# Taps of five of eight channel blocks summed by accumulating DMAs, with a six-row ring and fewer GpSimd drives, in a scan and expert kernel

**Profile.** One profiled execution on the slowest core, in us unless ns is written; L12 is line 12 of the kernel. 1 busy time (PEld: TensorE's weight loads), 2 busy tenths in 40 slices (PEclk: granted clock), 3 DMA queues, 4 the chain that ended last, 5 costly groups with the idle time before them and its releaser, 6 DMA issues.

```text
span 2003.5 us, 25091 instructions
## 1 busy us (share of the span) xinstructions
PE 1794.9 (90%) x9090; PEld 1172.4 (59%) x9090; DVE 1720.6 (86%) x1332; ACT 1336.0 (67%) x1926; POOL 1642.7 (82%) x508
## 2 busy tenths in 40 slices
PE   8778888887789899898899899899899999998999
PEld 3346666665555555555555555565677777765554
DVE  3699999999899999998899999998899999994111
ACT  3486667666577777766677777766877777773332
POOL 0298999987999999999999999999899999996100
PEclk9898999889789999999899999999999999999999
DMA  4655665686686677697776777697777777776100
GB/s 155 220 200 204 205 210 204 211 305 246 234 296 207 239 243 248 215 330 267 259 220 221 245 236 240 213 335 249 221 240 240 241 241 241 241 251 221 51 32 32
DMA packets 121691, 446.17 MB, mean 223 GB/s; under 512 B 10592, under 2 KB 43616, under 8 KB 88800
## 3 DMA queue, kind: packets, MB, share of 16 engines
q1 hardware_dynamic: 114800, 419.93, 59.8%
q0 software_dynamic: 6768, 24.64, 6.3%
HBM read 381.62 MB, written 62.91 MB: 222 GB/s over the span
## 4 chain that ended last, share of the span: by engine, by line
PE 39%; DVE 27%; issue 14%; POOL 12%; ACT 5%; DMA 3%; DVEq 0%; SPq 0%; POOLq 0%; ACTq 0%
DVE state L1323 16%; PE bank_a L665 10%; POOL prod L1461 9%; PE y_ps L606 9%; DVE row L1305 7%; PE row L600 3%; PE bank_b L665 3%; DVE conv L1297 3%; PE row L687 3%; PE row L563 2%; PE bank_b L520 2%; POOL drive_rows L1453 2%; DMA yy_d<-yy 2%; ACT decay L1018 2%; PE bank_a L676 1%
## 5 line engine op out<-in xcount | busy, mean ns | idle before, releaser
L1461 POOL TENSOR_TENSOR prod<-state,c_rows 128x2048 f32<-128x2048 f32 x256 | 1168.6, 4571 | 121.9 <-DVE state L1323 71.5
L1323 DVE TENSOR_TENSOR_SCAN state<-decay,row 128x1024 f32<-128x1024 f32 x365 | 830.3, 2283 | 23.0 <-POOL prod L1461 7.8
L606 PEld LDWEIGHTS y_ps<-ident,prod 128*128 128x128 f32 x4096 | 488.3, 146 | 293.8 <-issue 153.7
L606 PE MATMUL y_ps<-ident,prod 128*128 128x128 f32 x4096 | 559.1, 283 | 89.0 <-POOL prod L1461 88.7
L1018 ACT ACTIVATE decay<-delta,a 128x1024 f32<-128x1024 f32 x365 | 411.6, 1140 | 54.0 <-DVE state L1323 53.4
L1305 DVE TENSOR_TENSOR row<-du,row 128x1024 f32<-128x1024 f32 x301 | 364.3, 1210 | 28.2 <-PE row L563 28.0
L665 PE MATMUL bank_a<-w_o,xnT 128*128 128x512 f32 x816 | 380.8, 596 | 7.0 <-ACT sums L1085 7.0
L1453 POOL TENSOR_TENSOR drive_rows<-du,b_rows 128x1024 f32<-128x1024 f32 x147 | 355.3, 2417 | 6.9 <-DMA b_rows<-bc_d 6.9
L1323 DVE TENSOR_TENSOR_SCAN state<-row,drive_rows 128x1024 f32<-128x1024 f32 x147 | 334.1, 2272 | 11.4 <-POOL prod L1461 7.9
L1018 ACT ACTIVATE row<-delta,a 128x1024 f32<-128x1024 f32 x147 | 164.2, 1117 | 205.4 <-DVE state L1323 205.3
L563 PE MATMUL row<-parts,sel 96*128 96x512 bf16 x602 | 188.0, 394 | 70.1 <-DVE state L1323 63.8
(11 more groups left out here) (162 smaller groups left out, 1913.5 us busy)
## 6 DMA issues: line engine op xcount, KB each, us to landing
c_rows<-bc_d SPq DMA_DIRECT2D x256, 1024.0 KB, 5.8
xrow<-in_x SPq DMA_DIRECT2D x32, 512.0 KB, 8.2
skip<-u_d SPq DMA_DIRECT2D x32, 512.0 KB, 8.1
yy_d<-yy SPq DMA_DIRECT2D x32, 512.0 KB, 9.8
u_d<-conv SPq DMA_DIRECT2D x24, 512.0 KB, 7.5
ctx<-u_d SPq DMA_DIRECT2D x48, 256.0 KB, 6.8
x<-in_x SPq DMA_DIRECT2D x24, 512.0 KB, 10.6
x<-yy_d POOLq DMA_DIRECT2D x24, 512.0 KB, 9.6
```

The source lines that it names most:

```text
L606: last = nc.tensor.matmul(y_ps[:, i * P:(i + 1) * P], source[:, i * P:(i + 1) * P], ident[:, :], start=(first and i % (H // P) == 0), stop ...
L1323: nc.vector.tensor_tensor_scan(state[:, q % STATES, :], factor, term, 0.0, ALU.mult, ALU.add).then_inc(scan_done, 1)
L1461: nc.gpsimd.tensor_tensor(prod[:, i:i + 2, :], state[:, i:i + 2, :], c_rows[:, i:i + 2, :], ALU.mult).then_inc(prod_ready, 1)
```

**Old kernel.**

| | before |
|---|---|
| median of 3 runs | 2007.42 us (2005.49 to 2011.07) |
| profiled execution, its own time | 2005.32 us |
| span of that execution | 2003.5 us |
| TensorE (PE) busy | 1794.9 us, 90% |
| VectorE (DVE) busy | 1720.6 us, 86% |
| GpSimd (POOL) busy | 1642.7 us, 82% |
| ScalarE (ACT) busy | 1336.0 us, 67% |
| mean DMA rate | 223 GB/s |

**Reference program.**

```python
x1 = einsum('ed,bld->bel', in_proj_w, ctx)
xc = causal_conv(x1, conv_w)                  # 4 taps, each channel by itself
u = silu(xc + conv_b)
x_dbl = einsum('ke,bel->bkl', x_proj_w, u)    # dt_lo (32), Bm (16), Cm (16)
delta = softplus(dt_proj_w @ dt_lo + dt_proj_b)
state = state * exp(delta * A) + (delta * u) * Bm     # 16 states, 1024 steps in order
y = sum over the states of state * Cm
x = x + swap((y + D * u) * silu(layernorm(x)))
y = layernorm(x) @ W_base + b_base
x = x + y + sum of the two best experts' (h @ B_w) * gate
```

**Patch.** In the projection of batches two to four, the channel blocks 0, 2, 3, 4 and 6 of each batch no longer have their taps added by VectorE. ScalarE writes four scaled copies of the projected half, one for each tap: into the conv slot, into yy, into conv slot 3 and into xn. Two accumulating DMAs, issued by GpSimd, then sum them: the first adds yy and xn, shifted by one step, to the conv slot and to slot 3; the second adds slot 3, shifted by two steps, to the conv slot. Blocks 1, 5 and 7 keep VectorE's taps.

The ring of C rows has six rows in place of four, so three pairs of rows are held. GpSimd's drives have one buffer in place of two. The batches two and three take B rows 1, 3, 7, 10 and 13 on GpSimd, where before they took 1, 3, 6, 8, 11 and 14, and 8 only in blocks with more than one half to project. The first block of batch one has one row fewer too. The other rows are driven by way of TensorE and VectorE.

To make place, the parts of B are kept once and copied by ScalarE at each batch's start, w_x shares conv slot 3 and is loaded again for each batch, and the row sum and the squares of the expert layer are taken in two halves with sums as their output. The diff, cut to its core:

```diff
 LATE = 9
+FROM_PARTS = 3
 FIRST_SPLITS = 6
 FIRST_TAIL = NBLK - LATE
-RING, DECAYS, STATES, PRODS, DRIVES = 4, 3, 4, 4, 2
+RING, DECAYS, STATES, PRODS, DRIVES = 6, 3, 4, 4, 1
 
 
 
@@ -41,8 +42,10 @@
     return 12 if n == 13 and 11 not in ON_POOL[E] else DECAY_AT[n]
 
 
-FRONT = [[(0, 0), (0, 1), (1, 0)], [(1, 1), (2, 0), (2, 1)], [(3, 0), (3, 1)], [(4, 0), (4, 1), (5, 0)],
-         [(5, 1), (6, 0), (6, 1)], [(7, 0), (7, 1)], [], []]
+FRONT = [[(0, 0), (0, 1), (1, 0)], [(2, 0), (2, 1), (1, 1)], [(3, 0), (3, 1)], [(4, 0), (4, 1), (5, 0)],
+         [(6, 0), (6, 1), (5, 1)], [(7, 0), (7, 1)], [], []]
+FINISH = [(), (0,), (1, 2), (3,), (4,), (5, 6, 7), (), ()]
+SCALED = (0, 2, 3, 4, 6)
 
 
 def front_halves():
@@ -91,10 +94,19 @@
 
 
 
-COMPLETE = [[U for U, h in (HALVES[E - 1][2:] if E else []) + HALVES[E][:2] if h == 1] for E in range(NBLK)]
-
-
-B_ROWS = (1, 3, 6, 8, 11, 14)
+COMPLETE = [[(E // NE + 1) * NE + c for c in FINISH[E % NE]] if E // NE + 1 < B else [] for E in range(NBLK)]
+
+
+
+
+TAP_INDEX, S_HALF_INDEX = ({u: i for i, u in enumerate(u for row in HALVES for u in row if (u[0] % NE in SCALED) == scaled)}
+                           for scaled in (False, True))
+S_AT = [next((row[1][0] for row in [HALVES[E]] if len(row) > 1 and row[1] in S_HALF_INDEX), None) for E in range(NBLK)]
+S_BEFORE = [sum(U is not None for U in S_AT[:E]) for E in range(NBLK + 1)]
+
+
+KEPT = 5
+B_ROWS = [(1, 3, 6, 11, 14), (1, 3, 7, 10, 13), (1, 3, 7, 10, 13), (1, 3, 6, 11, 14)]
 
 
 
...
@@ -152,21 +164,22 @@
 
 
         w_in = sb("w_in", [P, 2, NK, P])
-        w_x = sb("w_x", [P, NE, P])
         w_bdt = sb("w_bdt", [P, DI])
         ch = sb("ch", [P, NE, NC + 2])
         ctx = sb("ctx", [P, NK, L])
-        conv = sb("conv", [P, 2, L])
+        conv = sb("conv", [P, 4, L])
+        w_x = conv[:, 3, :].rearrange("p (k c) -> p k c", c=P)
         xd = sb("xd", [P, L])
-        parts = sb("parts", [96, 2, L], BF16)
+        parts = sb("parts", [96, L], BF16)
+        new_parts = conv[0:96, 0, :].bitcast(BF16)[:, 0:L]
         xrow = sb("xrow", [P, L])
-        gsum, gmean, gsq, glnvar, grstd, gbias = (sb(n, [P, 1]) for n in ("gsum", "gmean", "gsq", "glnvar", "grstd", "gbias"))
+        gstats = sb("gstats", [P, 6])
+        gsum, gmean, gsq, glnvar, grstd, gbias = (gstats[:, i:i + 1] for i in range(6))
 
         a = sb("a", [P, NE, DS + 1])
-        bT = sb("bT", [P, NE, 2 * DS])
         sel = sb("sel", [96, DS], BF16)
         c_rows = sb("c_rows", [P, RING, L])
-        b_rows = sb("b_rows", [P, len(B_ROWS), L])
+        b_rows = sb("b_rows", [P, KEPT, L])
         drive_rows = sb("drive_rows", [P, DRIVES, L])
         delta = sb("delta", [P, 2, L])
...
         w_o = sb("w_o", [P, NE, DI])
         w_ra = sb("w_ra", [P, NE, NH + NEX])
         ident = sb("ident", [P, P])
...
                 rows = bc_d[b, DS + n:DS + n + 2, :].rearrange("(o n) l -> o (n l)", o=1)
-                sp.dma_start(c_rows[:, s:s + 2, :].rearrange("p n l -> p (n l)"), rows.to_broadcast([P, 2 * L])).then_inc(c_in[k % 2], 16)
+                sp.dma_start(c_rows[:, s:s + 2, :].rearrange("p n l -> p (n l)"), rows.to_broadcast([P, 2 * L])).then_inc(c_in[k % (RING // 2)], 16)
 
             def load_b(b, i):
 
                 sp.wait_ge(bc_out, 16 * (b + 1))
-                if (b * NE, B_ROWS[i]) not in P_INDEX:
+                n = B_ROWS[b][i]
+                if (b * NE, n) not in P_INDEX:
                     return
-                last = max([0] + [P_INDEX[s] + 1 for s in P_STEPS if s[0] < b * NE and s[1] == B_ROWS[i]])
+                last = max([0] + [P_INDEX[s] + 1 for s in P_STEPS if s[0] < b * NE and s[1] == B_ROWS[s[0] // NE][i]])
                 after(sp, pool_drive, last)
-                sp.dma_start(b_rows[:, i, :], bc_d[b, B_ROWS[i]:B_ROWS[i] + 1, :].to_broadcast([P, L])).then_inc(b_in[i], 16)
+                sp.dma_start(b_rows[:, i, :], bc_d[b, n:n + 1, :].to_broadcast([P, L])).then_inc(b_in[i], 16)
 
             def store_yy(E):
...
@@ -461,6 +487,9 @@
                     if 7 <= m <= 10:
                         for s in range(NE + 2 * (m - 7), NE + 2 * (m - 7) + 2):
                             load_us(b + 1, s)
+                if r == NE - 3 and m == 6 and b + 1 < B:
+                    sp.wait_ge(taps_summed, 16 * S_BEFORE[E])
+                    sp.dma_start(w_x[:, :, :], t_in["w_x"]).then_inc(w_x_in, 16)
                 if r == NE - 1 and m == 5 and b + 2 < B:
                     for k in range(NK):
...
@@ -558,9 +590,12 @@
                     pe.wait_ge(first_split, FIRST_SPLITS)
                 elif n == 0 and E % NE == 0:
                     pe.wait_ge(split_done, E // NE)
+                source = new_parts if E and E % NE == 0 and n < FROM_PARTS else parts
+                if E and E % NE == 0 and n >= FROM_PARTS:
+                    pe.wait_ge(parts_moved, E // NE)
                 after(pe, scan_done, q - 1)
                 for h in range(2):
-                    last = nc.tensor.matmul(row[n % 2][:, half(h)], sel[:, n:n + 1].to_broadcast([96, P]), parts[:, E // NE % 2, half(h)], start=True, stop=True)
+                    last = nc.tensor.matmul(row[n % 2][:, half(h)], sel[:, n:n + 1].to_broadcast([96, P]), source[:, half(h)], start=True, stop=True)
                 last.then_inc(b_ready, 1)
 
             def turn_b(b, bank):
@@ -905,6 +940,34 @@
                     last.then_inc(delta_ready, 1)
 
 
+            def scaled_taps(E, i, backs):
+
+                U, h = HALVES[E][i]
+                c, x, scaled = U % NE, front_bank(E, i), (conv[:, U % 3, :], yy, conv[:, 3, :], xn)
+                for back in backs:
+                    to, tap = scaled[back][:, half(h)], ch[:, c, NC - 1 - back:NC - back]
+                    if back == 0:
+                        act.wait_ge(x_ready, HALF_INDEX[U, h] + 1)
+                        if h == 0 and U >= NE + 3:
+                            act.wait_ge(*stored(U - 3))
+                        if h == 0 and U % 3 == 0:
+                            new_parts_free(E // NE)
+                        nc.scalar.activation(to, x[:, :], ACT.Identity, bias=ch[:, c, NC:NC + 1], scale=tap)
+                    elif back == 2:
+                        if h == 0:
+                            act.wait_ge(u_used, NE)
+                            after(act, us_used, E // NE * 2 * NE)
+                            after(act, taps_summed, 16 * S_BEFORE[E])
+                        nc.scalar.activation(to, x[:, :], ACT.Copy, scale=tap)
+                    elif back == 3:
+                        if h == 0:
+                            after(act, xn_turned, 2 * (E - LATE + 1))
+                        nc.scalar.activation(to, x[:, :], ACT.Copy, scale=tap)
+                    else:
+                        if h == 0:
+                            after(act, yy_out, 16 * E)
+                        nc.scalar.activation(to, x[:, :], ACT.Copy, scale=tap).then_inc(x_taken, 1)
+
             def begin_conv(E, i):
 
...
             def finish_u(U):
 
                 if U >= NE:
-                    act.wait_ge(conv_done, HALF_INDEX[U, 1] + 1)
-                    u = conv[:, U % 2, :]
+                    if U in S_AT:
+                        act.wait_ge(taps_summed, 16 * (S_BEFORE[S_AT.index(U)] + 1))
+                    else:
+                        act.wait_ge(conv_done, TAP_INDEX[U, 1] + 1)
+                    u = conv[:, U % 3, :]
                 else:
                     act.wait_ge(first_done, U + 1)
                     u = decay[:, U % DECAYS, :]
...
-                nc.scalar.activation(parts[64:96, b % 2, :], xd[64:96, :], ACT.Copy).then_inc(split_done, 1)
-
+                nc.scalar.activation(new_parts[64:96, :], xd[64:96, :], ACT.Copy).then_inc(split_done, 1)
+
+
+            def move_parts(b):
+
+                act.wait_ge(split_done, b)
+                act.wait_ge(b_ready, R_BEFORE[b * NE])
+                nc.scalar.activation(parts[:, :], new_parts[:, :], ACT.Copy).then_inc(parts_moved, 1)
+
+            def new_parts_free(b):
+
+                if b:
+                    act.wait_ge(b_ready, R_INDEX[b * NE, FROM_PARTS - 1] + 1)
 
...
@@ -1029,22 +1111,42 @@
                     act.wait_ge(x1_ready, 16 * (j + 1))
                 else:
                     act.wait_ge(x1_tail, 2 * (j - FIRST_TAIL))
+                after(act, nmean_ready, j)
+                if j <= FIRST_TAIL:
+                    after(act, sum_out, 16 * (j - 1))
+                    for h in range(2):
+                        nc.scalar.activation(sums[:, H:], x1_place(j)[:, half(h)], ACT.Copy, accum_out=rowsums[:, h:h + 1]).then_inc(rowsums_ready, 1)
+                        act.wait_ge(rowsums_ready, 2 * j + h + 1)
+                    nc.scalar.activation(nfirst[:, :], rowsums[:, 0:1], ACT.Copy, scale=-1.0 / DI).then_inc(nfirst_ready, 1)
+                    act.wait_ge(nfirst_ready, j + 1)
+                    after(act, xn_ready, j)
```

(94 more changed lines are left out.)

89 lines of the change are left out of this document (51 added, 38 removed).

**Predicted.** VectorE and GpSimd together, TensorE close behind, were taken to hold the middle batches; two thirds of 26 us there (17) and a quarter of batch one's 22 us (6) make 23 us off 2007: 1984 us, range 1966 to 2008.

**After the run.** Run time stayed within half a per cent, down by 0.18%.

The changed kernel takes 2004.59 us (median of 20 runs, 2000.35 to 2006.92), the kernel before, run beside it, 2007.59 us (20 runs, 2003.18 to 2011.59). The ratio of the two is 0.9982, with a 95% interval of 0.9975 to 0.9989: a gain of 3 to 4 us, clear of the noise, and about a seventh of what was forecast.

The account below looks back on a forecast made before the run.

Parts of the forecast that it names:

- VectorE and GpSimd together hold the middle batches: From 1030 to 1530 us, VectorE and GpSimd were said to bind, busy 480 and 476 of 500 us, TensorE 460.
- VectorE loses 67 us of taps and gains 15 us of drives: VectorE, batches one to three: 15 blocks of six taps leave, 67 us; twelve drives come in batches two and three, 15 us.
- Batch one gains 6 us: Batch one: VectorE has 22 us less to do, of which a quarter, 6 us, was counted as gain.
- ScalarE gains about 3 us for each of 15 blocks and has room: ScalarE, in the 15 blocks with moved taps: about 3 us more work each, with room for it.
- The middle gains 17 us: Batches two and three: some 26 us less work and waiting, of which two thirds, 17 us, was counted as gain.
- The deeper ring takes away most of the 18 us of waits for C rows: GpSimd in the middle batches: the deeper ring should remove most of the 18 us in which it waited for C rows.
- The strongest way to the other side: GpSimd waits at the second accumulating DMA for the first: 3 us in each of 15 blocks, 2029 us; chance of slower 0.14.

**Why the prediction was wrong in size.**

The prediction was 1984 us, 23 us below the kernel before. The change gave 3 to 4 us. The direction was right.

**The main cause.** Moving the taps has a price on GpSimd and ScalarE that took back nearly all that the relief of VectorE and the deeper ring gave. With both of these costs cut out of the changed kernel (the accumulating DMAs replaced by one-column writes, ScalarE's copies for three taps made 32 columns wide) it took 1980.3 us, 28 us less than before (ratio 0.9861). In the changed kernel these two costs are there and take 24 of the 28 us. Cut one at a time they gave 11 us (DMAs) and 7 us (copies). In the traces 17 us of what came back with both cuts lie in batch one. The 28 us are near the 23 us of the forecast, but that is in part luck: against the kernel before, 10.7 us of them lie in batch one (6 forecast), 9.6 in batches two and three (17 forecast) and 3.8 in batch four (none forecast).

**"VectorE and GpSimd together hold the middle batches."** Right for load that is added to the kernel before, and not enough for load that is taken away. With the taps moved and all else as before, so that GpSimd has the DMA issues and keeps its drives, the kernel took 2036.1 us, and with everything but the taps, so that VectorE has the new drives and keeps its taps, 2031.7 us. But with the DMA issues taken out of the changed kernel, about 20 us of GpSimd's work in batches two and three, these took 905.0 us, where the changed kernel takes 903.1. After the change GpSimd no longer holds them.

**"VectorE loses 67 us of taps and gains 15 us of drives."** Right in kind: 90 tap instructions fewer and 13 drives more. In size it was 44 us and not 52, because the lengths of neighbouring records overlap by about 0.08 us: in the kernel before a tap of 0.75 us is followed by the next instruction after 0.67.

**"Batch one gains 6 us."** This is the step that failed worst: it lost 6.6. The sum charged GpSimd's issues to the middle batches alone and took its idle time in batch one (busy 395 of 470 us) as room for them. Without the DMAs batch one took 422.0 us, which is the forecast gain, 6.5 us against 428.5, and with them 435.1. With the DMAs issued but thinned to a sixteenth of their bytes it stayed at 435.5, so it is the issue and not the traffic. The price of an issue was right, 1.07 us forecast and 1.0 us measured as busy time, but two of them, 2 us, made each of four blocks 3.3 us longer. Behind an issue the results of GpSimd come later. VectorE waits for a drive and for a product, TensorE waits for the product too and goes on at a lower granted clock (0.71 and not 1.00 of full speed), and VectorE then waits for TensorE's sum y_ps ahead of its next scan: 4.60 us of waits at the start of block 3, against 1.19 without the DMAs. The Trainium skill, GPSIMD Engine Reference, section "When to use GPSIMD", says that for a DMA issued there a pair of GpSimd's own cores writes the descriptors; the trace agrees as far as it goes, as the drive behind an issue was there 3.60 us after the issue began with the full DMA and 3.64 us with the thin one. In the Trainium skill, DMA: Bandwidth & Descriptors, section "SWDGE vs HWDGE vs iDMA", accumulating element by element in a DMA is tied to GpSimd's path; no run here tried another.

**"ScalarE gains about 3 us for each of 15 blocks and has room."** The size was short and the conclusion wrong. It is 69 us busier, not 45. The taps themselves account for 37 us, the difference to the kernel with everything but the taps (1405.0 to 1367.7). The other 32 us come from what the estimate left out, the row sums and squares of the expert layer in halves among them. And room on the average (it is idle 100 us in batch two) is not room where the copies stand. In block 2 of batch one they stand in order ahead of decays, the softplus, three table loads and the silus, 15 us of the path, and ScalarE's share of the chain went from 5% to 13%. With the copies narrow, which saves about 0.40 us in each of 90 (0.28 for 0.68), the kernel took 7 us less.

**"The middle gains 17 us."** It gained 2.3 in the traces. Of what is missing, 7.3 us came back with the accumulating DMAs and the wide copies both cut. Most of the rest is a term that the sum carried as an average. The blocks with index 5 keep VectorE's taps (block 7 of the next batch) and have one drive more on VectorE; they went from 54.4 to 58.0 us in both batches, and blocks 6 from 53.3 and 53.1 to 54.5 and 54.2, nearly 10 us together. These blocks show it with everything but the taps as well (blocks 5: 57.9 and 58.3 us) and not with the taps alone (55.0 and 55.0), so the cause is on the side of the drives and not of the taps. Two drive buffers in place of one left them at 57.3 and 57.7, so it is not the buffer. VectorE is busy 55.2 us of these 58.0, where it had 53.7 of 54.4. Blocks 6 have as many drives on GpSimd as before and still lengthen, so the number alone doesn't explain it. Whether it is the number of rows on GpSimd or their new order (1, 3, 7, 10, 13) was not tried.

**"The deeper ring takes away most of the 18 us of waits for C rows."** Right: all of it went. In time it showed only as part of the whole: 23.4 us of waits at the drives came with the single buffer, and putting the second buffer back moved them to the products and gave 4 us.

**The strongest way to the other side** was GpSimd standing at the second accumulating DMA until the first had landed, at 3 us for each block. It never stood there: 0.3 us in 15 issues. The 3 us a block came true in four blocks of batch one, by the issues themselves.

**What stays open** is what holds batches two and three once all this is removed. With the DMAs and the wide copies cut they are 9.6 us shorter than before, and VectorE still idles 25 and 31 us in them. TensorE's part of the chain rose from 88 and 109 us to 173 and 182 us with the change. But leaving out half of its expert products in the changed kernel shortened batch two by 1 us only and made batch three 2 us longer, with the granted clock down from 0.98 to 0.94. That is no proof either way, since TensorE ran slower with the cut.

**What to carry to other kernels.**

Where engines hand small pieces round in a ring, idle time is not room: an instruction put in front of one on which the ring waits costs more than its own length, here 3.3 us for 2 us. Price the receiving engines of a move at the place where the new work stands in their queues, in every stage, also where the engine that is relieved is the bound and they are not. And when a load is shifted between two full engines, do the sum block by block: an average hid that some blocks got a drive and kept their taps.

**What the hardware showed that was not expected.**

- Less matmul work made both kernels slower. With 8 of 16 expert matmuls left out beside each of 23 blocks, the changed kernel went from a ratio of 0.9982 to 1.0033 and the kernel before from 1 to 1.0089. TensorE's granted clock over the profiled execution was 0.931 and 0.923, where the changed kernel had 0.958 and the kernel before 0.963. TensorE stood more often at the lower of its two levels (1.2 and 2.4 GHz), and it had idled more: 70 us of batch two in the changed kernel with the cut, where it had 44. The Trainium skill, TensorE: Matmul & The Clock Gate, section "What's actually happening", says that the throttled state is the default and activity releases it; the traces agree, 0.98 to 0.94 in the same stretch of batch two.
- The time that an accumulating DMA from SBUF to SBUF takes to land made no block longer here. With a sixteenth of the bytes every block of batch one but the first was equal to 0.1 us, though the DMA engines' mean share in that batch went from 0.75 to 0.65.
- Behind such an issue GpSimd starts its next instruction early and finishes it late. Drives written as 3.18 us are followed by the next start after 2.34 us, and the mean of a drive in batches one to three is 2590 ns, against 2415 ns without the DMAs. The starts give the spacing of the instructions, but the recorded ends tell when others can go on. In the changed kernel 22 waits of over 0.2 us ended on a GpSimd instruction that overlapped the next one by over 0.3 us; each time the waiting engine began 0.03 to 0.13 us after the recorded end, and 0.36 to 0.97 us after the next instruction's start.
